# Both biases by products of ones, gamma times W2 turned on TensorE from one layout, and new orders

### What does this kernel compute?

```python
def hypergraph_conv(x, adj, W, b):
    H = (adj != 0).astype(x.dtype)
    w = adj.reshape(N, -1)[:, :C]              # first row of adj
    xw = jnp.einsum('ncd,hd->nch', x, W)
    Dn = jnp.einsum('nce,ne->nc', H, w);  Dn = jnp.where(Dn > 0, 1.0 / Dn, 0.0)
    Be = H.sum(axis=1);                   Be = jnp.where(Be > 0, 1.0 / Be, 0.0)
    m = Be[:, :, None] * jnp.einsum('nce,nch->neh', H, xw)
    return Dn[:, :, None] * jnp.einsum('nce,neh->nch', H, m) + b

h = layer_norm(relu(hypergraph_conv(x, adj, W1, b1)), gamma, beta)
y = hypergraph_conv(h, adj, W2, b2) + x
out = _layernorm(x + y)          # x: 32 x 256 x 256, hidden width 512
```

### What was edited?

The biases are no longer broadcast by the load: both are loaded as one row into a cleared tile, and TensorE multiplies this by ones; ScalarE copies b1 out and halves b2. The turned copy of W2 is not loaded: ScalarE subtracts the mean from gamma times W2, and TensorE turns it in eight blocks, from which ScalarE and VectorE cut g. On ScalarE the first edges go ahead of the first x, and all engines have a new order.

```diff
+        minus_gain_mean = sb("minus_gain_mean", [P, B])
...
+        b_rows = sb("b_rows", [P, DH + D])
...
+        g_ps = (y_ps, o_ps)
...
-            sp.dma_start(b1_all[:], b1_b2[0:DH].partition_broadcast(P)).then_inc(b_loaded, 16)
             load_adj(2)
             load_x(2)
-            sp.dma_start(b2_in[:], b1_b2[DH:DH + D].partition_broadcast(P)).then_inc(b2_loaded, 16)
             load_adj(3)
             load_x(3)
...
-            sp.dma_start(w2t_in[:], w2t_gamma).then_inc(w2t_loaded, 16)
             store(0)
             store(1)
+            store(2)
             store_last(1)
-            store(2)
             sp.wait_ge(stored, 16 * (N - 1 + B))
...
-            widen_mean(0)
-            widen_mean(1)
-            halve_gamma()
+            make_skip(0)
             cut_x(3)
-            cut_g(0)
-            cut_g(1)
             widen_beta(0)
...
+            def keep_b1():
+                act.wait_ge(b1_spread, 1)
+                act.activation(b1_all[:], z_ps[:, 1], ACT.Copy).then_inc(b1_kept, 1)
+
             def halve_b2():
-                act.wait_ge(b2_loaded, 16)
-                act.activation(b2_all[:], b2_in[:], ACT.Copy, scale=HALF).then_inc(b2_halved, 1)
+                act.wait_ge(b2_spread, 1)
+                act.activation(b2_all[:], o_ps[:, 1], ACT.Copy, scale=HALF).then_inc(b2_halved, 1)
...
+            def centre_gain(b):
+                act.wait_ge(mean_made, 1)
+                act.activation(gain[:, b], gain[:, b], ACT.Identity,
+                               bias=minus_gain_mean[:, b:b + 1]).then_inc(centred, 1)
+
             def cut_g(b):
-                act.wait_ge(centred, B * (b + 1))
-                act.activation(g_hi[:, B * b:B * (b + 1)], g[:, B * b:B * (b + 1)], ACT.Copy).then_inc(ghi_made, 1)
+                act.wait_ge(g_turned, b + 1)
+                act.activation(g_hi[:, :, b * P:(b + 1) * P], g_ps[b][:], ACT.Copy).then_inc(ghi_made, 1)
 
...
             act.dma_start(adj_in[:, 0, 1], adj_t[0, :, 1]).then_inc(first_adj_loaded[1], 16)
+            act.wait_ge(rows_cleared, 1)
+            act.dma_start(b_rows[0:1], b1_b2.partition_broadcast(1)).then_inc(b_loaded, 16)
             act.wait_ge(consts_made, 1)
             act.activation(one_root[:], ones[:, 0:1], ACT.Sqrt).then_inc(one_root_made, 1)
             cut_row0(0, 0)
-            cut_x(0)
             cut_row0(0, 1)
             scale_edges_hi(0, 1)
             scale_edges_lo(0, 1)
+            cut_x(0)
+            cut_s(0, 0)
             cut_row0(1)
-            cut_s(0, 0)
             cut_s(0, 1)
+            keep_b1()
             scale_edges_hi(1, 0)
             scale_edges_hi(1, 1)
             cut_w1(1)
             cut_a(0)
...
+            def gain_means():
+                dve.wait_ge(gain_made, B)
+                dve.tensor_scalar(minus_gain_mean[:], gain_sum[:], -1.0 / DH, None, ALU.mult).then_inc(mean_made, 1)
...
+            def cut_g(b):
+                dve.wait_ge(ghi_made, b + 1)
+                part = slice(b * P, (b + 1) * P)
+                dve.tensor_tensor(g_lo[:, :, part], g_ps[b][:], read(g_hi[:, :, part]),
+                                  ALU.subtract).then_inc(glo_made, 1)
+
...
+            dve.memset(b_rows[:], 0.0).then_inc(rows_cleared, 1)
             make_h(0, 0)
             make_h(0, 1)
             invert_counts(0)
             cut_factor_hi(0)
+            scale_edges_hi(0, 0)
             cut_factor_lo(0)
-            scale_edges_hi(0, 0)
             scale_edges_lo(0, 0)
             cut_x(0)
+            cut_s(0, 0)
             make_h(1, 0)
             make_h(1, 1)
-            cut_s(0, 0)
+            cut_s(0, 1)
             invert_counts(1)
             clamp_degrees(0)
             cut_factor_hi(1)
-            cut_s(0, 1)
             invert_degrees(0)
             cut_factor_lo(1)
-            node_scale(0)
             cut_w1(0)
             scale_edges_lo(1, 0)
             scale_edges_lo(1, 1)
+            node_scale(0)
             cut_a(0)
             cut_s(1)
+            clamp_degrees(1)
             make_h(2, 0)
             make_h(2, 1)
-            clamp_degrees(1)
             invert_degrees(1)
             invert_counts(2)
             node_scale(1)
             cut_factor_hi(2)
+            scale_z(0, 0)
             cut_factor_lo(2)
-            scale_edges_lo(2, 0)
-            scale_z(0, 0)
-            scale_edges_lo(2, 1)
             make_h(3, 0)
             make_h(3, 1)
+            scale_edges_lo(2, 0)
+            scale_edges_lo(2, 1)
+            invert_counts(3)
             scale_z(0, 1)
-            invert_counts(3)
             cut_a(1)
             cut_factor_hi(3)
+            clamp_degrees(2)
+            invert_degrees(2)
+            cut_factor_lo(3)
+            node_scale(2)
+            scale_edges_lo(3, 0)
+            cut_s(2)
+            scale_z(1, 0)
+            scale_edges_lo(3, 1)
+            weigh_gain(0)
+            weigh_gain(1)
+            gain_means()
             cut_t(0, 0)
-            clamp_degrees(2)
-            cut_s(2)
...
             out_stats(2, 1)
+            out_moments(2, 1)
             add_up(3, 1)
-            out_moments(2, 1)
             out_stats(3, 1)
+            invert_roots(2)
             out_moments(3, 1)
-            invert_roots(2)
+            normalise_out(2, 0)
+            normalise_out(2, 1)
             invert_last_root(0)
-            normalise_out(2, 0)
             invert_last_root(1)
             normalise_last_out(1)
-            normalise_out(2, 1)
             out_shift(2)
 
         @block.tensor
...
+            def spread_b1():
+                pe.wait_ge(b_loaded, 16)
+                pe.matmul(z_ps[:, 1], ones[:], b_rows[:, 0:DH], start=True, stop=True).then_inc(b1_spread, 1)
+
+            def spread_b2():
+                pe.matmul(o_ps[:, 1], ones[:], b_rows[:, DH:DH + D], start=True, stop=True).then_inc(b2_spread, 1)
 
...
+                if b == 1:
+                    pe.wait_ge(b1_kept, 1)
...
+            def turn_gain(b):
                 pe.wait_ge(consts_made, 3)
-                pe.wait_ge(mean_spread, B)
-                for b in range(B):
-                    mm = pe.transpose(gain_mean_ps[:, b * P:(b + 1) * P], gain_mean_wide[:, b], ident[:])
-                mm.then_inc(mean_turned, 1)
+                if b == 1:
+                    pe.wait_ge(b2_halved, 1)
+                pe.wait_ge(centred, b + 1)
+                for h in range(HB):
+                    mm = pe.transpose(g_ps[b][:, h // B, (h % B) * P:(h % B + 1) * P],
+                                      gain[:, b, h * P:(h + 1) * P], ident[:])
+                mm.then_inc(g_turned, 1)
...
+            spread_b1()
+            gather_x_hi(0, 0)
             stay_warm(2)
-            gather_x_hi(0, 0)
-            stay_warm(1)
             gather_x_lo(0, 0)
             gather_x_hi(0, 1)
+            spread_b2()
             gather_x_lo(0, 1)
             both_ways_hi(1, 0)
+            both_ways_lo(1, 0)
             both_ways_hi(1, 1)
-            both_ways_lo(1, 0)
             both_ways_lo(1, 1)
             first_hidden_hh(0)
+            first_hidden_hh(1)
             first_hidden_lh(0)
-            first_hidden_hh(1)
+            first_hidden_hl(0)
             first_hidden_lh(1)
-            first_hidden_hl(0)
             first_hidden_hl(1)
             gather_x_hi(1, 0)
             gather_x_lo(1, 0)
...
             both_ways_hi(3, 1)
             both_ways_lo(3, 0)
-            hidden_lo(1, 1)
-            spread_mean()
             both_ways_lo(3, 1)
             hidden_hi(2, 0)
-            turn_hidden(1, 0)
+            turn_gain(0)
+            turn_hidden(0, 1)
             hidden_lo(2, 0)
             gather_x_hi(3, 0)
+            turn_gain(1)
             gather_x_lo(3, 0)
```

More of the change, by code:

```diff
@@ L3, with hypergraph_kernel @@
 from contextlib import ExitStack
-def hypergraph_kernel(nc, x, adj_t, w1t, w2, w2t_gamma, b1_b2, gamma, beta, out):
+def hypergraph_kernel(nc, x, adj_t, w1t, w2, b1_b2, gamma, beta, out):
     f32 = mybir.dt.float32
@@ L47, in hypergraph_kernel @@
         gain_sum = sb("gain_sum", [P, B])
[L48 to L52, removed]
+        minus_gain_mean = sb("minus_gain_mean", [P, B])
         g_hi = sb("g_hi", [P, HB, D], f32r)
         g_lo = sb("g_lo", [P, HB, D], f32r)
-        b2_in = sb("b2_in", [P, D])
+        b_rows = sb("b_rows", [P, DH + D])
         b1_all = sb("b1_all", [P, DH])
@@ L118, in hypergraph_kernel @@
         o_ps = ps("o_ps", [P, B, D])
+        g_ps = (y_ps, o_ps)
         beta_w2_ps = o_ps[:, 0]
-        gain_mean_ps = y_ps[:, 0]
         t_of = [t_ps[:] if k % B == 0 or k <= B * 2 else s_ps[:, 0] for k in range(B * N)]
@@ L131, in hypergraph_kernel @@
         w2_loaded = sem("w2_loaded")
+        rows_cleared = sem("rows_cleared")
         b_loaded = sem("b_loaded")
-        b2_loaded = sem("b2_loaded")
+        b1_spread = sem("b1_spread")
+        b1_kept = sem("b1_kept")
+        b2_spread = sem("b2_spread")
```

(173 more changed lines are left out.)

### Where does the old version spend its time?

How to read it: one execution, slowest core, us unless ns; L and a number is a source line. 1 busy time by engine, 2 the same in 40 slices (tenths; PEclk the granted TensorE clock), 3 DMA queues, 4 the chain that set the end, 5 groups by cost and what they waited for, 6 DMA issues and landing times.

```text
span 58.0 us, 1130 instructions; the slowest of 8 cores (56.4 to 58.0 us)
## 1 busy us (share of the span) xinstructions
PE 48.7 (84%) x332; PEld 44.4 (77%) x332; DVE 44.9 (77%) x134; ACT 34.3 (59%) x84; POOL 31.0 (54%) x55
## 2 busy tenths in 40 slices
PE   3995988799739999999999999999999999991000
PEld 3994977687529899889869988999999999980000
DVE  0049899541989989999999999687998993789900
ACT  1818568250196969266893474991895064948800
POOL 4202108935009103927999699998746979830000
PEclk9999999999999999999999999999999999999995
DMA  0598789799999910000000000000000000044063
GB/s 0 143 310 278 120 225 122 54 236 312 324 270 355 380 51 6 0 0 0 0 0 0 0 6 0 11 0 0 0 0 0 0 6 0 11 178 184 0 219 143
DMA packets 3174, 5.71 MB, mean 99 GB/s; under 512 B 352, under 2 KB 992, under 8 KB 3168
## 3 DMA queue, kind: packets, MB, share of 16 engines
q1 hardware_dynamic: 2880, 5.38, 34.5%
q10 hardware_dynamic: 288, 0.26, 1.3%
HBM read 4.59 MB, written 1.05 MB: 97 GB/s over the span
## 4 chain that ended last, share of the span: by engine, by line
PE 60%; DMA 18%; DVE 9%; SPq 5%; issue 2%; DVEq 1%
DMA adj_in<-adj_t 18%; PE z_ps L891 17%; PE y_ps L891 15%; PE s_ps L891 9%; PE a_ps L891 6%; PE o_ps L891 6%; PE t_ps L977 5%; PE s_ps L977 2%; SPq L239 1%; SPq L236 1%; DVE HT L594 1%; DVE pre L662 1%; DVE bn_o L700 1%; DVE res L725 1%; DVE res L695 1%
## 5 line engine op out<-in xcount | busy, mean ns | idle before, releaser
L594 DVE TENSOR_SCALAR_CACHE_REDUCE HT<-adj_in 128x256 fp32r<-128x256 f32 x8 | 3.0, 416 | 5.6 <-DMA adj_in<-adj_t 5.6
L316 POOL TENSOR_TENSOR y_lo<-y_all,y_hi 128x256 fp32r<-128x256 f32 x8 | 5.9, 741 | 0.4 <-ACT y_hi L458 0.3
L897 PE MATMUL o_ps<-ones 128*128 128x128 f32 x24 | 5.2, 391 | 1.0 <-POOL ones L336 1.0
L662 DVE SCALAR_TENSOR_TENSOR pre<-z_ps,dn,b_all 128x512 f32<-128x512 f32 x8 | 5.9, 736 | 0.0
L304 POOL TENSOR_TENSOR HTb_lo<-adj_in,HTb_hi 128x2 fp32r<-128x2 f32 x4 | 0.9, 225 | 8.9 <-ACT HTb_hi L391 5.3
L396 ACT ACTIVATE HTb_hi<-HT,be_hi 128x256 fp32r<-128x256 f32 x7 | 3.4, 500 | 3.8 <-DVE be_hi L603 3.8
L458 ACT ACTIVATE y_hi<-y_all 128x256 fp32r<-128x256 f32 x8 | 3.3, 415 | 3.9 <-DVE y_all L686 3.9
L897 PEld LDWEIGHTS o_ps<-ones 128*128 128x128 f32 x24 | 4.8, 296 | 1.0 <-POOL ones L336 1.0
L891 PE MATMUL z_ps<-w1t_hi,a_hi 128*128 128x512 f32 x16 | 5.3, 410 | 0.0
L299 POOL TENSOR_TENSOR skip<-x_in,b_all 128x512 f32<-128x512 f32 x4 | 5.2, 1305 | 0.0
L891 PE MATMUL z_ps<-w1t_hi,a_lo 128*128 128x512 f32 x16 | 5.1, 400 | 0.0
(11 more groups left out here) (129 smaller groups left out, 156.9 us busy)
## 6 DMA issues: line engine op xcount, KB each, us to landing
x_in<-x SPq DMA_DIRECT2D x4, 256.0 KB, 7.8
adj_in<-adj_t SPq DMA_DIRECT2D x3, 256.0 KB, 9.5
out<-res SPq DMA_DIRECT2D x3, 256.0 KB, 2.5
w2t_in<-w2t_gamma SPq DMA_DIRECT2D x1, 514.0 KB, 9.7
w1t_in<-w1t SPq DMA_DIRECT2D x2, 256.0 KB, 5.5
w_in<-w SPq DMA_DIRECT2D x1, 512.0 KB, 9.5
b_all<-b_b SPq DMA_DIRECT2D x1, 256.0 KB, 9.5
gamma_all<-gamma SPq DMA_DIRECT2D x1, 256.0 KB, 9.3
```

The costliest lines, as they stand in the source:

```text
L316: pool.tensor_tensor(y_lo[:, n, b], y_all[:, n % RING, b], read(y_hi[:, n, b]), ALU.subtract).then_inc(ylo_made, 1)
L594: dve.tensor_scalar(HT[:, n, e], adj_in[:, n, e], 0.0, FEW, ALU.not_equal, ALU.add, accum_out=counts[:, n, e:e + 1]).then_inc(ht_made, 1)
L662: dve.scalar_tensor_tensor(out=pre[:, n % RING, b], in0=z_ps[:, b], scalar=dn[:, n, b:b + 1], in1=b1_all[:], op0=ALU.mult, op1=ALU.add).th ...
L897: pe.matmul(o_ps[:, 0, 0:P], ones[:], ones[:], start=True, stop=True)
```

### How long did it take before?

| what | before |
|---|---|
| time, median of 3 runs | 60.26 us (59.88 to 61.02) |
| the profiled execution | 59.86 us; span of its slowest core 58.0 us |
| busy: PE, DVE, ACT, POOL | 48.7 (84%), 44.9 (77%), 34.3 (59%), 31.0 (54%) us |
| broadcast of b1 (`b_all`), of b2 (`b_in`) | 256.0 KB, 9.5 us from issue to landing; 128.0 KB, 11.5 us |
| load of W2 turned, with gamma | 514.0 KB, 9.7 us |
| stores (`out<-res`) from SP | three of 256.0 KB, 2.5 us; one of 128.0 KB, 1.7 us |

### Faster or slower?

New time over old: 1.0343, so slower.

The kernel became slower: 62.62 us median (62.16 to 64.99) against 60.64 us for the kernel before on the same chip, a ratio of 1.0343, 95% interval [1.0258, 1.0427]. The profiled execution took 62.63 us, and the span of its slowest core was 60.0 us, against 59.86 and 58.0 us before. So of the 2.77 us between the two profiled executions 2.0 us lie within the spans, which the traces explain; where the other 0.77 us lie is open.

The account below looks back on a forecast made before the run. TensorE was taken to bound the kernel, by its unbroken run's start and work from about 18 us. Terms -1.3 + 0.4 + 0.66 - 0.4, about -0.65 us with a little more for earlier edges, gave 59.5 us, range 58.4 to 60.6 us.

Parts of the forecast that it names:

- the term for the eight turns of the gain: In TensorE's full stretch, eight turns of gamma W2 replace two old ones, adding 0.66 us straight to the end.
- Most of the 1.3 us wait gone: TensorE's wait for the first biased tile, behind the third sample's edge load, would mostly vanish; -1.3 us in the sum.
- The step on the loads: Without the bias broadcasts (0.38 MB) queued ahead, the third sample's edges load one to two microseconds earlier.
- The products of the biases: Two 768-column bias products on TensorE, 0.7 to 2.6 us, mostly in waits and filler; 0.4 us of real delay.
- The strongest way to a slower kernel named in the prediction: Small bias load or its product holds TensorE's queue ahead of the first gather, losing 1.5 us; slower by over 2%: 0.12.
- The 61.3 us named for that case: Kernel time predicted if 1.5 us were lost ahead of the first gather to the bias load or its product.
- The second sample's edges: Made behind a cut of S after the change, so TensorE's 0.6 us wait for their low part may stay.
- Six more turns, 0.66 us "straight to the end": Eight gain turns replace two in TensorE's full stretch; four take 0.44 us, the old two 0.22 us; 0.66 us added.
- The tail, 0.4 us: After TensorE's run, the last store to be issued becomes one of half the size, taking 0.4 us off.

### Why was the prediction wrong?

It forecast 59.5 us, a gain of about 0.65 us, and gave the slower outcome 12%. The kernel took 62.62 us against 60.64 us, a ratio of 1.0343 [1.0258, 1.0427].

**The main cause was not in the sum: VectorE is held by GpSimd just where TensorE now depends on it.** The step that failed is the term for the eight turns of the gain: they were priced at their own length, 0.66 us on balance, and the wait for what they turn was put at nothing. It measured 1.30 us. The change lets TensorE wait for gain products, their mean and ScalarE's centring, all in the middle of its unbroken run. On GpSimd it moved the first sample's skip, 512 columns, in between a short cut and the cut of the last x. These two then lay beside VectorE's second gain product and the mean: the product took 1.77 us instead of 0.79 us, the mean of two columns 1.15 us, and TensorE waited 1.3 us ahead of the first gain turn on all eight cores. With the skip alone moved back the mean took 0.17 us, the wait was 0.33 us, the run from the first turn of a tile to TensorE's last product 0.80 us shorter, and the kernel took 61.32 us, 2.1% over before instead of 3.4%. The 0.33 us that were left stand behind the cut of x, which still held the second gain product; that it causes them was not tested. With the two GpSimd calls swapped, so that both still lay there, nothing changed: 1.13 us for the mean, 1.3 us of wait, 3.4% over before. With the gain turns later in TensorE's order the wait only moved to VectorE's next results, and the kernel took 63.26 us, part of it by a lower granted clock on some cores. The Trainium skill, SBUF — State Buffer, section "Who interferes with whom", states that a VectorE instruction with two inputs in SBUF contends with a GpSimd instruction that reads SBUF, and that the second to issue blocks. The trace agrees: the gain product's two inputs, W2 and gamma, were both loaded into SBUF, it began at 22.83 us, behind the skip's start at 22.32 us, and its record ends 0.54 us behind the end of GpSimd's skip. The mean reads a single small tile and was held all the same: it ended at 25.80 us, the cut of x at 25.77 us.

This price could be read before the change. VectorE multiplied W2 by beta in two products of the same size; on the slowest core of the kernel before, the second lay beside GpSimd's two cuts of the low part of g (start us, length us, instruction):

```profile
27.62 0.68 DVE L757 SCALAR_TENSOR_TENSOR w_in<-w_in,beta_all 128x512 f32<-128x512 f32 x1
...
28.23 1.77 DVE L757 SCALAR_TENSOR_TENSOR w_in<-w_in,beta_all 128x512 f32<-128x512 f32 x1
```

```profile
26.41 3.05 POOL L322 TENSOR_TENSOR g_lo<-g,g_hi 128x512 fp32r<-128x512 f32 x2 [1.44 <-ACT g_hi L510]
```

It is 1.77 or 1.78 us on all eight cores, but TensorE waited for neither product then, so it cost nothing there.

**"Most of the 1.3 us wait gone": the wait was real, but not the kernel's.** The prediction read it on the profiled core. It stood on two of the eight cores (1.32 and 1.18 us); on the other six TensorE reached that place without it, at 15.80 to 16.90 us. Averaged over the cores it was worth 0.31 us at most. After the change it is gone, yet the first turn starts at 16.79 us in the mean against 16.53 us. Five later variants of the changed kernel, with the same order up to there, give 16.28 to 16.61 us, so the early part is neither gain nor loss to within 0.3 us. The step on the loads held: the third sample's edges landed at 11.14 us instead of 12.56 us, the fourth's at 12.60 us instead of 15.08 us (means of the cores). But on most cores TensorE waited for something else, the second sample's edges, and its first product with W1 began at 12.48 us after the change instead of 11.82 us.

**The products of the biases: 0.4 us of delay was estimated, and none is to be seen ahead of the first gather.** The strongest way to a slower kernel named in the prediction, that the bias load or its product holds the first gather, did not happen: the first gather begins at 8.03 us in the mean against 8.23 us. The slowdown came by another way. The 61.3 us named for that case doesn't follow from its terms either: 59.5 and 1.5 us make 61.0 us.

**The second sample's edges.** That their wait may stay was right, but not for the reason given, a cut of S ahead of them: on the slowest core 1.7 us now stand ahead of all of their products. They wait for VectorE's node scale of the first sample, which the new order queues behind the cut of W1 and these edges' low parts; it ended 0.1 us ahead of them. In a run with the skip moved back and the old order for these edges, the products began 0.4 us earlier than with the skip moved back alone, and the first product with W1 only 0.07 us earlier. So this wait isn't the cause either.

**Six more turns, 0.66 us "straight to the end": about right for their length.** From the first turn to TensorE's last product the run grew by 1.90 us; 1.30 us of wait and 0.66 us of turns make 1.96 us. Turning all eight blocks twice added 0.65 us to that run for 0.88 us of work, so some of it hides. With the skip back and a tile's turn ahead of the gain turns, so that the wait was down to 0.17 us, the run was still 0.92 us longer than before.

**The tail, 0.4 us: mis-sized, it gave 0.1 us.** The last store from SyncE's queue did become half as large, but ScalarE's path to the other last store grew. ScalarE on the slowest core before, from the mean of the last tile to its store (start us, length us, instruction):

```profile
52.34 0.20 ACT L468 ACTIVATE minus_last_mean<-last_sum 128x1 f32<-128x1 f32 x1 [0.90 <-DVE res L725]
52.57 0.51 ACT L473 ACTIVATE last_sq<-res,minus_last_mean 128x256 f32<-128x256 f32 x1
...
55.12 0.38 ACTq L501 DMA_DIRECT2D out<-res  x1
```

And after:

```profile
54.62 0.20 ACT L447 ACTIVATE minus_last_mean<-last_sum 128x1 f32<-128x1 f32 x1 [0.91 <-DVE res L714]
55.23 0.29 ACT L485 ACTIVATE root_o<-mv_o,eps_quarter 128x2 f32<-128x2 f32 x1 [0.41 <-DVE mv_o L693]
55.43 0.49 ACT L452 ACTIVATE last_sq<-res,minus_last_mean 128x256 f32<-128x256 f32 x1
...
57.62 0.37 ACTq L480 DMA_DIRECT2D out<-res  x1
```

It is 2.78 us before and 3.00 us after, as the roots of the third sample now come first and wait for VectorE. That this is what ate the rest of the 0.4 us was read from the order and not tested.

The sum as it was, on the mean of the cores' spans: +0.26 us to the first turn, +1.30 us of wait, +0.66 us of turns, about -0.1 us in the tail and -0.06 us left over, 2.05 us. As later variants put that start at 16.28 to 16.61 us, the 0.26 us is no sure part of the change. The sum explains the spans; the 0.77 us that the two profiled executions differ by outside their slowest spans is in no term of it.

### What carries over to other kernels?

Before moving a GpSimd call, look at what VectorE runs beside it: an instruction that takes both inputs from SBUF, or a tiny one on SBUF alone, can be held until GpSimd's ends, and what matters is who waits for that result. A wait on the profiled core should be looked up on the other cores before it is booked as a gain; here it was on two of eight. When work is moved onto the engine that bounds the kernel, price its new inputs too, not only its own length. And look in the trace for the same form of instruction beside the same neighbour: here the kernel before already held one of 1.77 us beside one of 0.68 us.

### What did the runs show of the hardware that was not expected?

A mean of two columns on VectorE took 1.13 to 1.15 us beside a GpSimd instruction of 512 columns and 0.17 us without one, on each of eight cores. GpSimd paid as well: its skip took 1.74 us there, having started 0.10 us behind the first gain product, against 1.29 us for the second sample's skip later in the same trace. VectorE's instructions with one of two input tiles in PSUM were not stretched there: beside the cut of the last x in the kernel before, from 23.67 to 24.97 us, a bias addition took 0.73 us and the low part of a 0.68 us.

With the gain turns moved later TensorE waited 1.1 and 0.5 us close together on the slowest core, and was 43 to 47% busy from 24 to 27 us. On two of eight cores the granted clock then went from 1.00 to 0.50, from 2.4 to 1.2 GHz, for about 3 us, in most of which TensorE was fully busy; the other six waited as long and kept 1.00. The run from the first turn to the last product was 38.9 us on those two cores against 37.4 us. In each of the four executions of that variant two or three cores, not always the same, had a mean granted clock of 0.94 to 0.95.
